# Four graph layers on 8 cores: attention row from a VectorE column, fp32 products for one pair only, ten dummy products in one place, all orders rearranged

**Trace summary.** How to read it: one execution, slowest core, us unless ns; L and a number is a source line. 1 busy time by engine, 2 the same in 40 slices (tenths; PEclk the granted TensorE clock), 3 DMA queues, 4 the chain that set the end, 5 groups by cost and what they waited for, 6 DMA issues and landing times.

```text
span 149.9 us, 3245 instructions; the slowest of 8 cores (149.3 to 149.9 us)
## 1 busy us (share of the span) xinstructions
PE 145.2 (97%) x896; PEld 129.3 (86%) x896; DVE 106.3 (71%) x430; ACT 98.0 (65%) x234; POOL 59.3 (40%) x121
## 2 busy tenths in 40 slices
PE   7999999999999999999999999999999999989992
PEld 7999888988988878888999998888888898989891
DVE  1547677486418828390888969978789989999872
ACT  3366697494968474677657856775947677388820
POOL 3220210456317403869051080392722955335120
PEclk9999999999999999999999999999999999999999
DMA  5899976000000000000000000000000002002344
GB/s 94 217 278 286 296 134 206 5 4 0 0 0 2 2 0 4 0 0 2 0 0 4 2 0 4 0 0 0 0 0 2 7 2 70 0 0 77 131 149 140
DMA packets 6253, 7.94 MB, mean 53 GB/s; under 512 B 726, under 2 KB 4188, under 8 KB 6236
## 3 DMA queue, kind: packets, MB, share of 16 engines
q1 hardware_dynamic: 6092, 7.62, 18.0%
q10 hardware_dynamic: 144, 0.13, 0.3%
HBM read 5.65 MB, written 2.10 MB: 52 GB/s over the span
## 4 chain that ended last, share of the span: by engine, by line
PE 93%; DVE 3%; issue 1%; ACT 0%; POOL 0%; DVEq 0%; ACTq 0%; POOLq 0%
PE banks L848 44%; PE banks L866 8%; PE banks L808 6%; PE banks L1014 6%; PE banks L855 5%; PE banks L860 5%; PE banks L996 5%; PE banks L976 5%; PE banks L969 5%; PE banks L930 2%; PE banks L954 1%; DVE xs L710 1%; DVE gcn_sum L744 1%; PE banks L839 1%; PE banks L818 1%
## 5 line engine op out<-in xcount | busy, mean ns | idle before, releaser
L410 POOL TENSOR_TENSOR rstd<-var_eps,minus_half 128x2 f32<-128x2 f32 (+1 forms) x35 | 24.4, 700 | 67.5 <-DVE var_eps L672 67.5
L484 ACT ACTIVATE h_of<-xs,shift,rstd 128x256 f32<-128x256 f32 x48 | 26.4, 597 | 16.7 <-DVE shift L677 16.0
L661 DVE BATCH_NORM_STATS2 stats<-xs 128x6 f32<-128x256 f32 x64 | 23.7, 415 | 6.3 <-DMA xs<-in_x 6.3
L710 DVE SCALAR_TENSOR_TENSOR xs<-banks,xs 128x512 f32<-128x512 f32 x16 | 11.0, 686 | 13.5 <-issue 7.4
L848 PE MATMUL banks<-wts_hi,h2t_hi 128*128 128x512 f32 x32 | 13.0, 406 | 0.0
L848 PE MATMUL banks<-wts_hi,h2t_lo 128*128 128x512 f32 x32 | 12.5, 391 | 0.0
L848 PE MATMUL banks<-wts_lo,h2t_hi 128*128 128x512 f32 x32 | 12.5, 390 | 0.0
L848 PE MATMUL banks<-wts_hi,agg_hi 128*128 128x256 f32 x40 | 11.9, 297 | 0.0
L1014 PE MATMUL banks<-wts,agg_f 128*128 128x256 f32 x48 | 11.4, 381 | 0.2 <-ACT agg_f L586 0.2
L848 PE MATMUL banks<-wts_hi,h0t_hi 128*128 128x512 f32 x28 | 11.5, 411 | 0.0
L848 PE MATMUL banks<-wts_hi,agg_lo 128*128 128x256 f32 x40 | 11.3, 282 | 0.0
(11 more groups left out here) (116 smaller groups left out, 398.1 us busy)
## 6 DMA issues: line engine op xcount, KB each, us to landing
xs<-in_x SPq DMA_DIRECT2D x7, 256.0 KB, 7.7
wts<-in_w SPq DMA_DIRECT2D x7, 256.0 KB, 7.6
out<-xs SPq DMA_DIRECT2D x7, 256.0 KB, 2.3
adj_sb<-in_adj SPq DMA_DIRECT2D x8, 128.0 KB, 6.9
xs<-in_x SPq DMA_DIRECT2D x2, 128.0 KB, 2.5
wv_t_sb<-in_wv_t SPq DMA_DIRECT2D x1, 256.0 KB, 5.3
w_att_t_sb<-in_w_att_t SPq DMA_DIRECT2D x1, 256.0 KB, 9.3
gcn_bias_row<-in_b_gcn SPq DMA_DIRECT2D x1, 128.0 KB, 9.5
```

The lines of the kernel that those rows point to most:

```text
L410: pool.tensor_tensor(rstd[:, s, p, lo:hi], var_eps[:, s, p, lo:hi], minus_half[:, 0:hi - lo], ALU.pow)\
L484: last = act.activation(h_of[s][:, p % RING, b, :], xs[:, p, b, :], ACT.Relu, bias=shift[:, s, p, b:b + 1], scale=scale[:, p, b:b + 1])
L661: last = dve.bn_stats(stats[:, max(s - 1, 0), p, b, :], xs[:, p, b, :])
L710: dve.scalar_tensor_tensor(out=xs[:, p, lo:hi, :], in0=change, scalar=0.0, in1=xs[:, p, lo:hi, :], op0=ALU.max, op1=ALU.add).then_inc(done ...
```

**Timings so far.**

| | before |
|---|---|
| median of 3 runs (lowest to highest) | 152.21 us (151.51 to 152.35) |
| span of the profiled execution, slowest core | 149.9 us (all cores 149.3 to 149.9) |
| TensorE matmul busy | 145.2 us (97%) |
| VectorE busy | 106.3 us (71%) |
| ScalarE busy | 98.0 us (65%) |
| GpSimd busy | 59.3 us (40%) |
| chain that ended last | PE 93%, VectorE 3%, issue 1% |
| granted TensorE clock | 1.000 on core 4 |

**Computes.**

```python
h = jnp.maximum(_layernorm(x), 0.0);  x = x + L0(h, adj)
h = jnp.maximum(_layernorm(x), 0.0);  x = x + L1(h, adj)
h = jnp.maximum(_layernorm(x), 0.0);  x = x + L2(h, adj)
h = jnp.maximum(_layernorm(x), 0.0);  x = x + L3(h, adj)

def L0(X, A):            # three hops of learned attention
    Xw = X @ Wv + bv
    sj, si = Xw @ aw[:d, 0], Xw @ aw[d:, 0]
    e = leaky_relu(sj[:, None, :] + si[:, :, None] + ab[0], 0.2)
    T = A * exp(e);  T = T / (sum(T, -1) + 1e-12)
    H = 0;  Xk = X
    for k in range(3):
        H = H + Xk @ Wk[k] + bk[k];  Xk = T @ Xk
    return relu(H)
def L1(x, adj):          # mean of neighbours
    agg = adj @ x / max(sum(adj, -1), 1e-6)
    return relu(concatenate([x, agg]) @ W.T)
def L2(X, A):            # graph convolution
    Ah = A + eye;  dh = rsqrt(sum(Ah, -1))
    return relu((dh[:, None] * Ah * dh[None, :]) @ X @ kernel + bias)
def L3(x, A_shape):      # attention, the layer of the disputed row
    y = x @ w;  s = y @ a                      # = x @ (w @ a)
    A = tanh((s[:, None] + s[None, :]) / 8) * 8
    A = exp(where(A >= 0, A, 0.1 * A)) * A_shape
    A = A / sum(A, -1) * sum(A_shape, -1)
    return A @ x @ w
```

**Change tried.**

- Layer 3's row: VectorE multiplies the untransposed weights by `a` (broadcast to every partition) and sums each row into a column `wa_col`; TensorE turns the two halves of the broadcast column by two transposes. The load of the transposed weights (256 KB) is replaced by the load of `a` broadcast (128 KB).
- `WHOLE_GCN` and `WHOLE_ATT` hold pair 7 only; pairs 5 and 6 go the split way, with VectorE's low part. The buffers for whole aggregates now lie in `wts`.
- The dummies: 10 ahead of the first step, none elsewhere, where there were 16, 2, 4, 2 and 3.
- Pair 0's first-layer product signals on a semaphore of its own.
- The weights of W2 are the last block of the array and the fourth load; the order tables of SyncE, TensorE, ScalarE, VectorE and GpSimd and the PSUM bank table are all changed.

```diff
-WARM_UPS = {('turn0', 0): 16, ('turn0', 1): 2, ('score', 0): 4, ('turn0', 2): 2, ('w2', 0): 3}
+WARM_UPS = {('turn0', 0): 10}
...
-WHOLE_GCN = (5, 6, 7)
-WHOLE_ATT = (5, 6, 7)
+WHOLE_GCN = (7,)
+WHOLE_ATT = (7,)
...
 SP_ORDER = {
-    "ldx": [(0, 1), 2, 8, 17, 18, 19, 20, 28],
-    "ldwv": [3],
-    "ldsm": [4],
-    "ldw": [5, 6, 7, 9, 21, 25, 26],
-    "lda": [10, 11, 12, 14, 15, 16, 23, 27],
+    "ldx": [(0, 1), 3, 7, 10, 12, 13, 16, 17],
+    "ldwv": [5],
+    "ldsm": [2],
+    "ldw": [9, 11, 18, 21, 25, 26, 4],
+    "lda": [8, 14, 15, 19, 22, 23, 24, 28],
...
 PE_ORDER = {
-    "turn0": [(0, 1), 3, 14, 15, 29, 30, 55, 63],
-    "score": [2],
-    "sconst": [4],
-    "w2": [5, 6, 18, 19, 33, 34, 66, 72],
-    "w10": [7, 11, 24, 25, 41, 50, 83, 88],
+    "turn0": [(0, 2), 4, 13, 16, 27, 30, 51, 61],
+    "score": [3],
+    "sconst": [1],
+    "w2": [5, 6, 18, 23, 31, 36, 57, 75],
+    "w10": [8, 10, 24, 28, 40, 53, 82, 89],
...
-    "a4lo": [217, 218, 241, 262, 267],
-    "y": [232, 266, 271, 274, 277, 278, 284, (286, 287)],
+    "a4lo": [197, 221, 243, 255, 265, 275, 283],
+    "y": [235, 244, 268, 271, 284, 285, 289, (291, 292)],
...
+            def wacol(*_):
+
+                dve.wait_ge(w_landed[WATT], 16)
+                dve.wait_ge(done["att_in"], 16)
+                dve.wait_ge(done[f"wts_lo{W2}"], chunks)
+                for c in range(chunks):
+                    last = dve.tensor_tensor_reduce(halves(W2)[:, c, :], halves(WATT)[:, c, :], a_att_row[:, :],
+                                                    1.0, 0.0, ALU.mult, ALU.add, wa_col[:, c:c + 1])
+                last.then_inc(done["wa_col"], 1)
...
             def late(*_):
-                pe.wait_ge(done["att_in"], 16)
+                pe.wait_ge(done["wa_col"], 1)
                 bank_free("late", 0, 0, 1, ("wa_row", 1))
-                for o in range(chunks):
-                    last = pe.matmul(by_graph("late", 0, 0), a_att_sb[:, o:o + 1].to_broadcast([P, P]),
-                                     w_att_t_sb[:, o, :], start=(o == 0), stop=(o == chunks - 1),
-                                     skip_group_check=True)
+                for c in range(chunks):
+                    last = pe.transpose(by_graph("late", 0, 0)[:, c * P:(c + 1) * P], wa_col[:, c:c + 1].to_broadcast([P, P]),
+                                        ident[:, :])
                 last.then_inc(done["wa_row_ps"], 1)
...
         def whole(s, p):
-            return agg_f32[:, WHOLE_GCN.index(p) if s == 3 else len(WHOLE_GCN) + WHOLE_ATT.index(p)]
+
+            return wts[:, W10 + (s - 3) * RING + p % RING, :].rearrange("p (c b n) -> p c b n", c=chunks, b=G)
```

More of the change, by code:

```diff
@@ L24 @@
 BLOCKS = 7
-W2, W10, WL1, WGCN, WATT = 0, 1, 3, 5, 6
-DVE_SPLITS = 7
+W10, WL1, WGCN, WATT, W2 = 0, 2, 4, 5, 6
 SP_ORDER = {
-    "ldx": [(0, 1), 2, 8, 17, 18, 19, 20, 28],
-    "ldwv": [3],
-    "ldsm": [4],
-    "ldw": [5, 6, 7, 9, 21, 25, 26],
-    "lda": [10, 11, 12, 14, 15, 16, 23, 27],
[L34 to L38, removed]
+    "ldx": [(0, 1), 3, 7, 10, 12, 13, 16, 17],
[3 more added lines that the diff above has]
+    "lda": [8, 14, 15, 19, 22, 23, 24, 28],
+    "ldbk": [6],
+    "ldwa": [20],
+    "ldgb": [27],
+    "out": [29, 30, 31, 32, 33, 34, 36],
+    "outf": [35],
@@ L62 @@
+    "score": [3],
+    "sconst": [1],
[4 rows of a table added]
+    "trT": [11, 14, 25, 32, 44, 54, 79, 87],
+    "tin": [15, 17, 29, 35, 47, 59, 83, 90],
+    "tout": [19, 20, 33, 38, 50, 62, 86, 93],
+    "amT": [21, 39, 49, 55, 58, 68, 94, 99],
[4 rows of a table added]
+    "wgcn": [69, 76, 78, 85, 101, 112, 116, (120, 124)],
+    "late": [73],
+    "s4row": [84, 91, 103, 107, 114, 123, 125, (129, 132)],
+    "agg4": [92, 98, 110, 118, 119, 127, 130, (133, 135)],
+    "watt": [111, 115, 122, 126, 128, 131, 134, (136, 137)],
 }
 ACT_ORDER = {
-    "h0": [(0, 1), 4, 20, 23, 34, 39, 72, 81],
@@ L66 @@
-    "h0hi": [(2, 3), 8, 25, 27, 44, 45, 78, 89],
-    "whi": [(5, 6), 9, 10, 54, 58, 59, 62],
+    "h0": [(0, 2), 5, 21, 24, 32, 48, 66, 81],
+    "h0hi": [(1, 6), 8, 26, 27, 44, 51, 75, 88],
+    "whi": [10, 13, 33, 35, 39, 42, (3, 4)],
     "uhi": [7],
-    "bhi": [11],
[4 rows of a table removed]
[L74 to L88, removed]
+    "bhi": [9],
[4 rows of a table added]
@@ new lines @@
+    "trans": [20, 23, 41, 50, 64, 74, 102, 114],
+    "trt": [22, 25, 46, 53, 67, 79, 110, 116],
+    "inner": [28, 29, 49, 57, 71, 82, 112, 120],
+    "amt": [36, 62, 73, 84, 86, 96, 123, 133],
+    "h2": [47, 60, 72, 77, 85, 111, 127, 132],
+    "h2hi": [61, 63, 76, 78, 91, 117, 131, 134],
+    "hwagg": [69, 70, 87, 93, 99, 130, 140, 142],
+    "h3": [89, 92, 98, 105, 121, 141, 148, (152, 157)],
+    "a3hi": [90, 97, 100, 109, 129, 146, 149, (155, 159)],
+    "later": [101],
+    "h4": [108, 119, 128, 137, 147, 158, 160, (168, 172)],
@@ L89 @@
+    "th": [113, 122, 135, 143, 151, 162, 165, (170, 175)],
+    "lth": [115, 124, 136, 144, 153, 163, 166, (171, 176)],
+    "e4": [118, 125, 139, 145, 154, 164, 167, (173, 177)],
+    "a4hi": [126, 138, 150, 156, 161, 169, 174, (178, 179)],
     "outl": [180],
@@ L92 @@
 DVE_ORDER = {
[5 rows of a table removed]
[L98 to L106, removed]
[12 rows of a table removed]
-    "gpre": [146, 148, 165, 171, 199, 235, 245, (246, 255)],
[10 rows of a table removed]
[5 rows of a table added]
+    "wlo_d": [21, 25, 59, 69, 82, 187, (13, 15)],
+    "ulo": [17],
@@ L130 @@
+    "consts": [11],
+    "deg": [20, 33, 39, 52, 60, 95, 109, 127],
+    "blo": [23],
+    "degmax": [22, 35, 43, 61, 81, 99, 112, 131],
+    "att": [31, 38, 62, 75, 86, 97, 140, 168],
+    "rdeg": [27, 36, 73, 91, 100, 108, 120, 178],
+    "rrow": [34, 42, 63, 76, 88, 105, 145, 174],
[12 rows of a table added]
+    "gpre": [139, 153, 158, 175, 208, 238, 246, (256, 263)],
+    "x3": [147, 157, 165, 183, 210, 241, 248, (260, 267)],
+    "wacol": [74],
[9 rows of a table added]
 }
 POOL_ORDER = {
-    "rstd0": [(0, 1), 2, 4, 5, 6, 10, 19, 30],
-    "awsum": [3],
[4 rows of a table removed]
@@ L139 @@
[L139 to L143, removed]
[3 rows of a table removed]
+    "rstd0": [(0, 2), 3, 4, 7, 9, 12, 24, 28],
+    "awsum": [1],
[4 rows of a table added]
+    "self": [6, 19, 33, 36, 51, 71, 75, 79],
+    "gt": [15, 29, 48, 55, 65, 76, 78, 93],
+    "rstd3": [39, 44, 47, 50, 59, 80, 86, (88, 91)],
+    "gscale": [43, 45, 49, 52, 61, 83, 87, (89, 92)],
@@ L147 @@
+    "resc": [18, 32, 38, 41, 46, 58, 72, 97],
[3 rows of a table added]
 }
 BANK = {
-    "score": [2],
-    "sconst": [1],
-    "late": [4],
[3 rows of a table removed]
-    "trT": [0, 1, 5, 6, 1, 1, 6, 6],
-    "w10": [(2, 3), (4, 5), (2, 3), (0, 1), (6, 7), (4, 5), (4, 5), (2, 3)],
-    "amT": [4, 2, 0, 1, 3, 7, 5, 7],
[3 rows of a table removed]
[L162 to L165, removed]
+    "score": [7],
@@ L166 @@
+    "sconst": [3],
+    "late": [0],
[3 rows of a table added]
+    "trT": [5, 5, 7, 2, 0, 2, 0, 4],
+    "w10": [(1, 2), (3, 4), (3, 4), (0, 1), (6, 7), (3, 4), (6, 7), (0, 1)],
+    "amT": [0, 5, 4, 5, 0, 1, 6, 6],
[3 rows of a table added]
+    "wgcn": [2, 0, 4, 5, 5, 3, 7, (6, 4)],
+    "s4row": [0, 2, 4, 7, 5, 7, 3, (7, 6)],
+    "agg4": [5, 1, 2, 5, 0, 6, 0, (7, 1)],
+    "watt": [(7, 5), (1, 6), (2, 1), (5, 7), (1, 2), (5, 3), (4, 0), (6, 1)],
 }
-WARM_UPS = {('turn0', 0): 16, ('turn0', 1): 2, ('score', 0): 4, ('turn0', 2): 2, ('w2', 0): 3}
+WARM_UPS = {('turn0', 0): 10}
@@ L188, in in_order, with graph_layers @@
     return [unit[1:] for unit in sorted(found)]
-def graph_layers(nc, x, adj, w, wv_t, w_att_t, small, bk, b_gcn, out):
+def graph_layers(nc, x, adj, w, wv_t, a_att, small, bk, b_gcn, out):
     pairs, feat = x.shape[0], x.shape[3]
@@ L211, in graph_layers @@
         wts = sb("wts", [P, BLOCKS, width])
-        wts_hi = sb("wts_hi", [P, BLOCKS, width], F32R)
-        wts_lo = sb("wts_lo", [P, BLOCKS, width], F32R)
+        wts_hi = sb("wts_hi", [P, W2, width], F32R)
+        wts_lo = sb("wts_lo", [P, W2, width], F32R)
         w2u_hi = sb("w2u_hi", [P, chunks, feat + 2], F32R)
@@ L216, in graph_layers @@
         wv_t_sb = sb("wv_t_sb", [P, chunks, feat])
-        w_att_t_sb = sb("w_att_t_sb", [P, chunks, feat])
-        small_sb = sb("small_sb", [P, 9])
+        a_att_row = sb("a_att_row", [P, feat])
+        small_sb = sb("small_sb", [P, 7])
         aw_sb = small_sb[:, 0:4].rearrange("p (c j) -> p c j", c=chunks)
-        bv_sb, a_att_sb = small_sb[:, 4:6], small_sb[:, 6:8]
+        bv_sb = small_sb[:, 4:6]
         aw_sum = sb("aw_sum", [P, chunks])
+        wa_col = sb("wa_col", [P, chunks])
         wa_row = sb("wa_row", [P, feat])
@@ L268, in graph_layers @@
         agg_lo = sb("agg_lo", [P, 2, RING, chunks, G, P], F32R)
-        agg_f32 = sb("agg_f32", [P, len(WHOLE_GCN) + len(WHOLE_ATT), chunks, G, P]) if WHOLE_GCN or WHOLE_ATT else None
         def whole(s, p):
-            return agg_f32[:, WHOLE_GCN.index(p) if s == 3 else len(WHOLE_GCN) + WHOLE_ATT.index(p)]
```

(51 more changed lines are left out.)

**Forecast.** The prediction took TensorE to bound the kernel and summed 152.2 - 1.3 (split products) - 0.6 (attention row) - 0.5 (start) + 0.3 (new waits) = 150.1 us, range 148.2 to 152.0.

**Effect.** The edit cost 0.6% of the run time.

The changed kernel takes 153.01 us (median of 20 runs, 152.46 to 153.75), the kernel before 152.29 us (median of 20, 151.42 to 152.88). The ratio is 1.006, with a 95% interval of 1.0041 to 1.0079: the change makes the kernel 0.6% slower, where 1.4% faster was forecast.

The account below looks back on a forecast made before the run.

Parts of the forecast that it names:

- The bound: Whole kernel: TensorE, 97% busy and 93% of the chain, sets the time from the first dummy to the last product.
- The head start: Opening: without the dummies behind the first sixteen and with W2 loaded earlier, the first weight product starts 2.3 us earlier.
- The net of the start: Opening: 2.3 us earlier start less 1.8 us for first products at half pace, so 0.5 us gained.
- The shorter products: Pairs 5 and 6 of two layers, split instead of whole: 1.43 us a pair instead of 1.75, 1.3 us saved in all.
- The middle of the orders I count as neutral: Middle of the kernel: the rearranged order tables were taken to neither gain nor lose time.
- new waits: Near the end: VectorE's added work, while it is already 9.04 us busy of 10, was allowed 0.3 us of waits.
- shorter row: Attention row on TensorE: two transposes of about 0.11 us each instead of four records of 0.22 us, 0.6 us saved.
- the 3.5 of the sum: VectorE: four more low parts of 0.68 us each and the column add 3.5 us of work in all.
- The strongest way to the other side: Half pace through the first 8 us of products loses 4 us, VectorE's waits in the last 30 us 1.5: 153.5 us.

**Why the prediction was wrong.**

The measured outcome, 153.01 us against 152.29 us before (ratio 1.006), has one main cause: with ten dummy products instead of 27 in the opening TensorE falls idle, its granted clock drops to 0.50 (1.2 GHz instead of 2.4) from about 9 to 16 us, and the first 24 products with weights pass at half pace. With the 27 dummies put back and nothing else undone, the changed kernel took 151.92 us (ratio 0.996), 1.1 us less; the kernel before with ten dummies took 154.02 us (ratio 1.011), 1.5 us more. In a variant with 16 dummies the cores that kept the clock lasted 148.6 us on average and those whose mean clock read 0.989 lasted 150.3 us.

The clock is not the whole of the miss of 2.9 us. By the median core of the profiled executions the start, forecast as 0.5 us gained, lost 0.75; the middle, forecast as 1.6 us gained, gained 0.1; and the end, not in the sum, lost 0.4, together 3.1 us. With the 27 dummies back the changed kernel still does not beat the kernel before: the executions of before in which no core's mean clock read below 0.997 took 151.6 us (21 of 55), and with both the dummies and the old order of the last stores the changed kernel took 151.53. Its better ratio of 0.996 comes from the other 34 executions of before (152.6 us), in which the mean clock of a core or more read 0.989; where in these executions it fell is not shown.

- **The bound was right.** TensorE's queue was said to set the end, and it does: 94% busy, and the dummies and the split products that the runs put in or took out moved the end, though not in full.
- **The head start is the first failed step: the clock was seen, and its price about right, but it was set against a gain that came out at less than half.** The prediction took the half pace of the first dummies (0.21 us a record, 0.11 later), said that ten dummies would end before the pace doubles, and charged 1.8 us for 3 to 4 us at half pace. The half pace lasted longer, 9.2 to 16.0 us on the slowest core, and on six of eight cores it was a fall back: their records had already come 0.11 us apart from about 6 us on. The 24 products with W2 took from 11.4 to 15.95 us on the median core, 4.5 us instead of 3.0, so 1.5 us lost. Ahead of it stood an expected head start of 2.3 us, the sum of the dummies taken out behind the first sixteen. The first product with W2 started only 0.8 us earlier: the dummies had in part filled time in which TensorE would have waited anyway, for normalised rows from ScalarE (gaps of 1.28 and 0.88 us) and for the split parts. In the kernel before, ten dummies brought no head start at all (12.4 us instead of 12.2). Where 16 dummies at the start were enough to keep the clock, the later eleven turned out to be worth 1.0 us (core spans of 148.6 us without and 149.6 with them). This term failed: dummies in front of a wait cost part of their duration, here 1.0 of 2.3 us, and were counted in full. The net of the start, forecast as 0.5 us gained, was 0.75 us lost.
- **The shorter products were right in kind and half in size.** Splitting pairs 5 and 6 was to save 1.3 us; with the dummies in place the split form took 151.92 us and the whole form 152.53 us, so 0.6 us.
- **"The middle of the orders I count as neutral" was the second failed step.** The prediction allowed 0.3 us of new waits, for VectorE's added work near the end. TensorE's waits behind 16 us grew from 2.3 to 4.7 us in the slowest core, and nearly all of it lies between 60 and 120 us. They eat the 1.9 us of shorter products and shorter row: from the issue of the first 24 products with W2 to the last matmul it took 131.5 us before and 131.4 us after. The added low parts of VectorE are not their cause, since the waits hardly changed when these parts were taken out (4.4 against 4.6 us, with the 27 dummies). They lie at 63 us and between 100 and 112 us, in the rearranged order, where VectorE is 18.2 us busy of 20 (17.0 before). With three places moved in VectorE's table one wait went and another came for the piece put behind, and the time stayed (ratio 0.9977, interval 0.9945 to 1.001). What the traces show of the cause: VectorE's busy time grew by 6.1 us, not by the 3.5 of the sum. The low parts and the column measured 2.7 and 1.0 us; on top of that instructions of VectorE stretched beside GpSimd's, by 6.0 us in all where it was 2.3 before. The two shifts that TensorE waits for at 63 and 112 us are among them (0.65 and 0.62 us instead of 0.16). That this makes the waits is read from the traces and not tested: neither GpSimd's table nor any other was undone alone, so which moved entries bring the waits stays open.
- **The end was not in the sum.** The last two stores of SyncE had changed places, so 256 KB were issued just ahead of the last graph's store. That stretched the last product to the end from 2.9 to 3.3 us; with the old order of the stores it was 2.8 us again and the kernel took 151.53 us.
- **The strongest way to the other side was the right one.** It named half pace through the first products together with waits in the second half. Half pace came and cost 1.5 us where it said 4. The waits came too, 2.4 us of them where it said 1.5, but between 60 and 120 us instead of in the last 30. Its weight of 0.12 was too low.

The clock's behaviour is the one that the Trainium skill describes in "TensorE: Matmul & The Clock Gate", section "What's actually happening": "the default state is throttled, and activity releases the throttle." This case's trace agrees: the first dummies pass at 0.21 us a record and later ones at 0.11, and the clock goes back to 0.50 after the gaps. By that rule a sum for a change of the dummies starts from the clock of the opening, and only then asks what each dummy occupies.

**What to carry to other kernels.**

Dummy products that stand in front of real waits cost less than their own duration (here 1.0 us for eleven that held the queue for 2.3), and what they buy is the clock of the products behind them: price both, and do not take their duration as the gain of leaving them out. Where a program runs on eight cores and the slowest sets the time, a warm-up that is enough for half of the cores is not enough. When orders are rearranged as a whole, take the saved work as gained only after the waits behind it have been looked at; here 1.9 us less work came out as 0.1 us, while VectorE, which feeds TensorE, had little free time near 100 us. Look in the trace at each instruction that takes longer than others of its kind, and at what runs beside it, before putting a wait down to load. And look at every core's clock in every execution of the kernel before as well: its median can hold the very effect that the change is measured for.

**What the runs showed of the hardware.**

- The clock fell at 9.2 us in the changed kernel, on the slowest core. What TensorE did before: it stood idle for 1.28 us, and in 7 to 9 us it was busy for 0.83 us of 2.00. From about 6 us its records had passed at 0.11 us.
- The mean clock of a core can hide the dip. Core 0 of the changed kernel reads 1.000 like the kernel before, but its 24 products with W2 took 3.9 us instead of 2.9. Over 20 executions of the changed kernel the 24 core spans that read 1.000 last 150.2 us on average and the 25 that read 0.989 last 149.4. The first dummies pass at half pace on every core while the column reads 1.00. Ahead of the first clock event in a trace the pace of the matmuls is the better witness.
- With a store of 256 KB issued 0.5 us ahead, the last 128 KB took 2.1 to 2.4 us to land on the eight cores of the changed kernel; with the old order of the stores it took 1.7 to 1.9 us on seven cores and 2.2 on one.
- A VectorE instruction can take several times its usual time beside a GpSimd instruction. Shifts of 128x2 took 0.62 and 0.65 us instead of 0.16, row sums of 128x128 0.80 instead of 0.29, and 9 of the 16 stretched ones ended 0.01 to 0.02 us after the GpSimd instruction beside them (row sums 0.15 us after). It is not so beside every GpSimd instruction: row sums beside others kept their 0.29 us.
